# One core: the quantised feed-forward stage moved into the block of the attention stage, with its first tiles between the last attention outputs

**Trace summary.** How to read it: one execution, slowest core, us unless ns; L and a number is a source line. 1 busy time by engine, 2 the same in 40 slices (tenths; PEclk the granted TensorE clock), 3 DMA queues, 4 the chain that set the end, 5 groups by cost and what they waited for, 6 DMA issues and landing times. The chain is left out here.

```text
span 1054.9 us, 20422 instructions
## 1 busy us (share of the span) xinstructions
PE 903.5 (86%) x6970; PEld 467.6 (44%) x6970; DVE 724.6 (69%) x1540; ACT 605.0 (57%) x878; POOL 207.0 (20%) x273
## 2 busy tenths in 40 slices
PE   3239855899999998999999999999526999999996
PEld 3138833454454543544544445433113445545542
DVE  6876676857677775777767777674227788888882
ACT  6835456556555654555546565456114777777775
POOL 0059430000011110101011101001011343343330
PEclk9569968799899999999999999999877999999999
DMA  5193099523343532443535335321251121321211
GB/s 184 29 350 140 2 305 303 171 79 118 88 137 117 148 111 86 141 129 94 154 92 145 115 93 148 95 93 52 94 188 72 41 60 60 87 62 60 70 61 40
DMA packets 78600, 121.62 MB, mean 115 GB/s; under 512 B 10624, under 2 KB 44224, under 8 KB 77504
## 3 DMA queue, kind: packets, MB, share of 16 engines
q1 hardware_dynamic: 71936, 107.71, 33.0%
q10 hardware_dynamic: 6592, 12.98, 3.7%
HBM read 81.79 MB, written 38.54 MB: 114 GB/s over the span
## 5 line engine op out<-in xcount | busy, mean ns | idle before, releaser
L1171 DVE TENSOR_REDUCE attention_mx<-attention_R 128x1 f32<-128x320 f32 x640 | 282.6, 483 | 153.0 <-PE attention_R L727 150.1
L1002 ACT ACTIVATE attention_pr<-attention_ST 128x640 f32<-128x640 f32 x160 | 112.6, 705 | 108.6 <-PE attention_ST L747 107.3
L727 PE MATMUL attention_R<-attention_ks,attention_qs 96*128 96x320 bf16 x640 | 154.5, 311 | 22.7 <-DVE attention_mx L1171 13.6
L1002 ACT ACTIVATE room<-attention_ST 128x640 f32<-128x640 f32 x160 | 112.6, 705 | 99.9 <-PE attention_ST L747 95.7
L747 PE MATMUL attention_ST<-attention_qs,attention_ks 98*128 98x320 bf16 (+1 forms) x768 | 143.8, 307 | 0.6 <-ACT room L1002 0.6
L727 PEld LDWEIGHTS attention_R<-attention_ks,attention_qs 96*128 96x128 bf16 x640 | 55.3, 98 | 148.8 <-DVE attention_mx L1171 80.6
L1120 POOL TENSOR_TENSOR attention_qp<-attention_rr,attention_qp 128x320 bf16<-128x320 f32 x40 | 33.0, 825 | 359.9 <-ACT attention_qp L977 359.9
L806 PE MATMUL attention_PJ<-attention_xT,wqT 128*128 128x320 f32 x256 | 95.5, 473 | 6.1 <-DVE attention_rr L1164 4.6
L1186 DVE RECIPROCAL room<-room 128x80 f32<-128x80 f32 x128 | 80.8, 639 | 9.8 <-DMA room<-outs_scratch 9.8
L1429 PE MATMUL ffn_PG<-gT,ffn_xqT 128*128 128x512 bf16 x320 | 85.5, 391 | 2.1 <-issue 1.2
L1598 DVE SCALAR_TENSOR_TENSOR ffn_hid<-ffn_PU,ffn_sc,ffn_sg 128x512 f32<-128x512 f32 x80 | 59.9, 749 | 35.6 <-ACT ffn_sg L1522 34.2
(11 more groups left out here) (222 smaller groups left out, 1477.0 us busy)
## 6 DMA issues: line engine op xcount, KB each, us to landing
attention_qs<-parts_scratch SPq DMA_DIRECT2D x192, 80.0 KB, 2.7
outs_scratch<-room SPq DMA_DIRECT2D x32, 320.0 KB, 2.5
parts_scratch<-attention_qp SPq DMA_DIRECT2D x40, 240.0 KB, 2.3
room<-in_L_ffn_w_down_dram SPq DMA_DIRECT2D x8, 1024.0 KB, 6.5
room<-outs_scratch SPq DMA_DIRECT2D x32, 160.0 KB
attention_aT<-outs_scratch SPq DMA_DIRECT2D x32, 160.0 KB
ffn_ha<-h_scratch SPq DMA_DIRECT2D x20, 256.0 KB, 3.5
ffn_hf<-h_scratch SPq DMA_DIRECT2D x20, 256.0 KB, 2.9
```

What stands on the lines that cost most here:

```text
L727: mm(R[:, k, 0:SEQ], qsf[p][0:KR, 128 * t:128 * t + 128], ks[par][0:KR, 2 * p + t // 10, :], start=True, stop=True).then_inc(c_m.sem, 1)
L1002: nc.scalar.activation(pr[p % 2][:, unit // 2, 2 * (unit % 2):2 * (unit % 2) + 2, :], ST[n % 2][:, :, 0:SEQ], ACT.Exp).then_inc(c_e.sem, 1)
L1171: nc.vector.reduce_max(mx[p % 2][:, t:t + 1], R[:, t % 2, 0:SEQ], axis=AX.X).then_inc(c_mr.sem, 1)
```

**Timings so far.**

| | before |
|---|---|
| median of 3 runs | 1061.35 us (1055.13 to 1064.49) |
| profiled execution: time, span | 1056.66 us, 1054.9 us |
| TensorE matmul busy | 903.5 us (86%) |
| VectorE busy | 724.6 us (69%) |
| ScalarE busy | 605.0 us (57%) |
| GpSimd busy | 207.0 us (20%) |
| mean granted TensorE clock | 0.926 |

**Task.**

```python
h = concatenate([ssm_kernel(log_dt, B_ri, inv_A_real, A_imag, x, 512), txt], axis=1)   # 8 x 320 x 512
h = h + attention(layernorm(h), Wq, Wk, Wv, Wo, bo)     # 32 heads of 16, 8 key/value heads
h = h + ffn(layernorm(h), w_gate, w_up, w_down)

def qlinear(x, w):                                       # the three products of the feed-forward stage
    ws = mean(abs(w)) + 1e-5;  wq = clip(round(w / ws), -1, 1)
    xs = max(abs(x), axis=-1) / 127 + 1e-5;  xq = clip(round(x / xs), -128, 127)
    return (xq @ wq.T) * xs * ws
ffn = qlinear(silu(qlinear(x, w_gate)) * qlinear(x, w_up), w_down)    # 512 -> 2048 -> 512
```

**Patch.** The feed-forward stage has no block of its own any more: its code stands behind the last batch in the block of the attention stage, and its buffers are parts of the attention buffers (in PSUM too). In the last attention batch the down weights are loaded in eight halves of 128x1024, rounded on ScalarE behind the units of DOWN_ROUND, clipped on VectorE behind the units of DOWN_QUANT, and turned by transposing DMAs from the queue of SyncE. The rows of the first two tiles are loaded during the last group of the last batch. The step after the last batch is replaced: the last two groups of outputs are inverted on VectorE inside the steps of tiles -1 and 0, and the last three output projections stand between the gate and up products of tile 1. The functions of a tile are otherwise those of before. An excerpt:

```diff
+        DOWN_ROUND = ((0, 3), (0, 6), (1, 5), (1, 7), (2, 2), (2, 4), (2, 8), (3, 1))
+        DOWN_QUANT = ((0, 5), (0, 8), (1, 7), (1, 9), (2, 4), (2, 6), (3, 1), (3, 3))
+        NTI, HID, HALF = NB * SEQ // 128, 2048, 1024
+        dst_ = [carve(HALF) for _ in range(3)]
+        bias = carve(L)
+        hqT = [P["room"][:, at[0] - L - 3 * HALF + HALF * i:at[0] - L - 3 * HALF + HALF * (i + 1)].bitcast(BF16)
+               .rearrange("p (k t) -> p k t", k=16) for i in range(2)]
+        dT = [qp[:].rearrange("p n s t -> p (n s t)")[:, 0:8 * L].rearrange("p (k f) -> p k f", k=8),
+              xw[:, 0:4 * L].bitcast(BF16).rearrange("p (k f) -> p k f", k=8)]
+        dqb = [xw[:, 4 * L + L * i:5 * L + L * i].bitcast(BF16) for i in range(2)]
...
+        ha, hf, hc, sg, oo = [[p0[:, (2 * k + i) * L:(2 * k + i + 1) * L] for i in range(2)] for k in range(5)]
...
+        hid = [p1[:, HID * i:HID * (i + 1)] for i in range(2)]
+        hq = [p1[:, 2 * HID + HALF * i:2 * HID + HALF * (i + 1)].bitcast(BF16) for i in range(2)]
...
+        PG, PU = [[t[:, i, :] for i in range(2)] for t in ST]
+        PX = R[:, 0, :].bitcast(BF16).rearrange("p (c t) -> p c t", c=8)
+        PH = [t.bitcast(BF16).rearrange("p (c t) -> p c t", c=8) for t in (R[:, 1, :], OA[:])]
+        PD = PJ
...
+        def tiles(eng, tile):
+
+
+            with eng.Fori(0, (NTI - 4) // 2) as i:
+                for u in range(2):
+                    tile(i * 2 + 2 + u, i + 1, u, lambda d: True)
+            for t in range(NTI - 2, NTI + 2):
+                tile(t, t // 2, t % 2, lambda d: 0 <= t + d < NTI)
+
+        def first(tile, t, *between):
+
+            tile(t, t // 2, t % 2, lambda d: 0 <= t + d < NTI, *between)
+
...
-            for b in range(NB - 3, NB + 1):
+            for b in range(NB - 3, NB):
...
+                def load_half(n):
+                    if n >= 3:
+                        sp.wait_ge(s_dq, n - 2)
+                    r, h = n // 2, n % 2
+                    sp.dma_start(dst_[n % 3], I["w_down"][128 * r:128 * r + 128, HALF * h:HALF * h + HALF]).then_inc(s_dl[n % 3], 16)
+
+                def transpose_half(n):
+                    r, h = n // 2, n % 2
+                    sp.wait_ge(s_dq, n + 1)
+                    if n == 0:
+                        wait(sp, c_pj, c_pj.this(NB - 1))
+                    sp.dma_start(dT[h][:, :, 128 * r:128 * r + 128], dqb[n % 2], transpose=True).then_inc(s_dt[n % 2], 16)
+
...
+                def tile(t, half, par, has):
+                    if has(2):
+                        wait(sp, c_xq, c_xq.this(t))
+                        load_rows(t + 2, par)
+                    if has(-2):
+                        wait(sp, c_o, c_o.this(t - 2))
+                    if has(0):
+                        sp.dma_start(hf[par], h1d[bass.ds(t * 128, 128), :]).then_inc(cf[par].sem, 16)
+                    if has(-2):
+                        sp.dma_start(out[bass.ds((t - 2) * 128, 128), :], oo[par]).then_inc(co[par].sem, 16)
+
                 def step(b, par, has):
+                    last = not has(1)
                     for p in range(NP):
+                        if last and p == 0:
+                            for n in range(3):
+                                load_half(n)
+                            sp.dma_start(bias, I["bo"].partition_broadcast(128)).then_inc(s_bo, 16)
...
+                        if last and p:
+                            for n in ((0, 1), (2, 3), (6, 7))[p - 1]:
+                                transpose_half(n)
+                                if n < 4:
+                                    load_half(n + 3)
...
+                        if last and p == 2:
+                            for n in (4, 5):
+                                transpose_half(n)
+                                if n == 4:
+                                    load_half(7)
+                        if last and p == 3:
+                            wait(sp, c_av, c_av.this(b, 6))
+                            wait(sp, c_hs, c_hs.this(b - 2))
+                            wait(sp, c_hsm, c_hsm.this(b - 2))
+                            for t in range(2):
+                                load_rows(t, t)
...
+                load_outputs(NB - 1, 1, 2, True)
+                store_outputs(NB - 1, 3)
+                load_residual(NB - 1, 1)
+                load_outputs(NB - 1, 1, 3, True)
+                first(tile, 0)
+                first(tile, 1)
+                store_tails(NB - 1)
+                store_h1(NB - 1)
                 wait(sp, c_hs, c_hs.this(NB - 1))
                 wait(sp, c_hsm, c_hsm.this(NB - 1))
+                tiles(sp, tile)
+                for c in co:
+                    wait(sp, c, c.this(NTI // 2 - 1))
...
+                def tile(t, half, par, has, between=lambda n: None):
+                    if has(0):
+                        wait(pe, c_xe, c_xe.this(t))
+                        gate_up(t, par, 0)
+                        between(0)
+                    if has(-2):
+                        down(t - 2, par, 1)
+                    if has(0):
+                        for n in (1, 2):
+                            gate_up(t, par, n)
+                            between(n)
+                    if has(-1):
+                        transpose_hidden(t - 1, 1 - par, 0)
+                    if has(0):
+                        gate_up(t, par, 3)
+                    if has(1):
+                        transpose_rows(t + 1, 1 - par)
+                    if has(-1):
+                        if not has(-2):
+                            wait(pe, c_h1, c_h1.this(NB - 1))
+                            for q in s_dt:
+                                pe.wait_ge(q, 64)
+                        down(t - 1, 1 - par, 0)
+                        transpose_hidden(t - 1, 1 - par, 1)
+
+                def project_tile(k):
+                    for c in range(4):
+                        project_out(NB - 1, 1, k, c, False)
+
+                for gp in range(2):
+                    for ch in range(3):
+                        weighted(NB - 1, 1, 3, gp, ch, False)
+                first(tile, -1)
+                first(tile, 0)
+                first(tile, 1, project_tile)
+                tiles(pe, tile)
+
...
+                            if not has(1) and (p, unit) in DOWN_ROUND:
+                                round_half(DOWN_ROUND.index((p, unit)))
+                def round_half(n):
+                    act.wait_ge(s_dl[n % 3], 16 * (n // 3 + 1))
+                    nc.scalar.activation(dst_[n % 3], dst_[n % 3], ACT.Identity, scale=P["inv"][:, 2:3], bias=P["cst"][:, 0:1]).then_inc(s_dr, 1)
...
+                for gp in range(2):
+                    copy_outputs(NB - 1, 3, gp)
+                nc.scalar.activation(P["acc"][:, 0, 0:1], P["cst"][:, 2:3], ACT.Silu)
...
+                pool.wait_ge(s_bo, 16)
+                first(tile, -2)
+                normalise(NB - 1, 1, 2)
+                first(tile, -1)
+                normalise(NB - 1, 1, 3)
+                first(tile, 0)
+                first(tile, 1)
+                tiles(pool, tile)
...
+                def quantise_half(n):
+                    dve.wait_ge(s_dr, n + 1)
+                    if n >= 2:
+                        dve.wait_ge(s_dt[n % 2], 16 * (n // 2))
+                    q = dqb[n % 2]
+                    nc.vector.tensor_scalar(q, dst_[n % 3], ROUND, 1.0, ALU.subtract, ALU.min).then_inc(s_dqm, 1)
+                    dve.wait_ge(s_dqm, n + 1)
+                    nc.vector.tensor_scalar(q, q, -1.0, None, ALU.max).then_inc(s_dq, 1)
...
+                def tile(t, half, par, has, between=lambda n: None):
...
+                        between(n)
...
+                def invert_all(p):
+                    for k in range(4):
+                        invert(NB - 1, p, k)
+
+                def add_tile(n):
+                    if n == 0:
+                        add_tails(NB - 1)
+                    elif n < 3:
+                        add_residual(NB - 1, n - 1)
+
+                first(tile, -2)
+                first(tile, -1, lambda n: n == 2 and invert_all(2))
+                first(tile, 0, lambda n: n == 2 and invert_all(3))
+                first(tile, 1, add_tile)
+                tiles(dve, tile)
```

More of the change, by code:

```diff
@@ L456, in last, with attention_phase @@
         return b * self.n + (self.n if k is None else k)
[L459 to L468, removed]
+def attention_phase(nc, I, P, h0d, xhd, D_, h1d, out):
     HEADS, KVH, D, GRP = 32, 8, 16, 4
@@ L492, in attention_phase @@
         os_ = [carve(2, SEQ) for _ in range(2)]
-        xT = m.sb("xT", [128, 4, SEQ + TAIL])
+        xw = m.sb("xw", [128, 4 * (SEQ + TAIL) + 3 * L])
+        xT = xw[:, 0:4 * (SEQ + TAIL)].rearrange("p (c t) -> p c t", c=4)
         sn = [carve(SEQ) for _ in range(2)]
         vt = [m.sb(f"vt{i}", [128, 3, KVH, 32]) for i in range(2)]
-        xb = m.sb("xb", [128, 3, L])
+        xb = xw[:, 4 * (SEQ + TAIL):].rearrange("p (s l) -> p s l", s=3)
```

(160 more changed lines are left out.)

260 lines of the change are left out of this document (15 added, 245 removed).

**Forecast.** The prediction took a chain of latencies, not an engine, to bound the kernel around the seam between the stages. Its sum was 1061.35 - 41 + 5, about 1025 us, range 1012 to 1040 us.

**Outcome.** The kernel now needs 3.1% less time.

The changed kernel takes 1027.82 us (median of 4 runs, 1026.8 to 1029.01) beside 1062.7 us (1055.13 to 1064.49) for the kernel before: a ratio of 0.9685, 95% interval 0.9636 to 0.9735. The profiled executions are 1026.8 and 1056.66 us long, with spans of 1025.0 and 1054.9 us. So the traces account for 29.9 us; the rest of the 34.9 us between the medians lies in the scatter of the kernel before, whose profiled execution was one of its quicker ones.

What follows compares the result with a forecast made beforehand.

Steps and rivals of the forecast that it cites:

- following tile 0 and tile 1 in order: Seam from last weighted values to tile 2: first gate product near 752 us, tile 2 starting about 41 us earlier.
- The price in the last batch: Last attention batch: eight halves cost ScalarE about 1.05 us and VectorE about 1 us each; charged 5 us.
- The row that it leaned on: Last batch, scores and exponentials alternating: TensorE already busy 21.44 of 22 us, given for the 5 us charge.
- The rival: Last batch: eight transposing DMAs at 15 us each, 50 of 120 us hidden; about 1090 us; slower by over 1% 0.04.
- both terms: The 41 us saved between the last weighted values and tile 2, and the 5 us charged in the last batch.

**Why the prediction was right, and which term was off.**

- **The main cause.** The kernel is faster because the stretch between the last weighted values of attention and tile 2 of the feed-forward stage, a chain of latencies before, shrank from 82.93 us to 40.85 us, by 42.1 us. The prediction read 41 us from it, by following tile 0 and tile 1 in order. That step held, not only in its sum: counted from the end of the last weighted values, it put the first gate product at 5.4 us and tile 2 at 41 us, and they came at 4.1 us and 40.1 us.
- **What the 42.1 us are made of.** With the first tiles put back behind the last outputs, and all else left as changed, the kernel took 1048.0 us, and this stretch 60.59 us. So 19.7 us are the interleaving. The other 22.3 us were not told apart by runs but by comparing that kernel's trace with the trace of before, and their causes are argued, not shown. From the first gate product to tile 2 there were 14.1 us less (23.78 us beside 37.91 us): tile 0 no longer shares VectorE, ScalarE and TensorE with the down weights, whose clips of 1.22 to 2.27 us stood among its work on VectorE, and a table load of ScalarE of 1.28 us ahead of its first Silu now comes during the last outputs. Between the last residual sum and the first gate product there were 7.0 us less (11.88 us beside 18.85 us), where the border between two blocks had been: 5.0 us of it passed before the first rows were asked for, with the wait for the last stores among them, and 2.0 us behind that, where GpSimd waited for a bias that was fetched behind these rows. In the last outputs there were 1.2 us less.
- **The price in the last batch.** The term that was off in size: the prediction charged 5 us for rounding and clipping in the last batch. From the store of the sixth batch's rows, ahead of the last batch, to the last weighted values the changed kernel took 72.57 us and the kernel before 61.96 us, so the price was 10.6 us. With no preparation of the down weights at all these 72.57 us fell to 60.75 us; with its DMAs alone they were 63.06 us. The prediction's durations were about right (1.1 us for a clip of a half that was put at 1 us, 1.24 us for a rounding that was put at 1.05 us), but no step led from them to 5 us, and there was no term for a slower clock. The row that it leaned on, 720 to 742 us, shows the groups without row maxima, with VectorE busy for 5.07 of 22 us; in the 20 us ahead of them, with row maxima, VectorE was busy for 14.60 us, and behind the clips in that part of the program TensorE's holes of 1.35 and 1.27 us opened.
- **Which engine makes that price.** The clips on VectorE are enough for it: with clipping but no rounding the 72.57 us became 72.71 us (1028.11 us for the kernel). With rounding but no clipping they became 67.75 us (1021.69 us). The two don't add up: leaving out the clips saves 4.8 us, leaving out the roundings nothing. In the first two groups of the last batch VectorE still takes row maxima, two buffers deep; a clip of 1.1 us in between leaves TensorE idle for about 1.3 us and delays the shifts.
- **The clock behind it.** After these holes TensorE's granted clock was 0.66 from 720 to 740 us, where before it was 0.98, and the same projections took 2.07 us instead of 1.12 us. The Trainium skill, page "TensorE: Matmul & The Clock Gate", section "Part 1: The HAM clock gate (the "warmup" mystery)", says that the clock has two levels, 1.2 and 2.4 GHz, and follows how busy the engine has been; the trace agrees as far as the ratio 2.07 to 1.12 goes. About the same 400 products kept TensorE busy for 5.1 us longer than before (62.28 us beside 57.18 us), and it was idle for 5.5 us longer (10.29 us beside 4.78 us): about half of the 10.6 us is slower products, the other half idle time. With clipping alone, in the third group, from its first weighted values at 726.57 us to those of the fourth at 744.63 us, 18.06 us passed, beside 12.85 us before (718.79 to 731.64 us), with no row maxima left to delay. The products in it are the same, and their busy times add up to 19.2 us beside 13.6 us, so these 5.2 us are slower products. No run kept the clips and the full clock, so what the price would be there is open.
- **The rival.** The prediction feared that the transposing DMAs, of which no row told, hold up VectorE and the queue, at a guessed 15 us each. They took 1.2 to 1.4 us of SyncE's queue each and landed in 3.3 us at the median, and without them the kernel took 1028.77 us, no less than with them.
- **The net of the move.** If the 14.1 us in tile 0 are all due to the down weights, moving their preparation saved 14.1 us there and cost 10.6 us in the last batch: about 3.5 us. The rest of the gain is the interleaving, the border and the bias.

The time, 1027.82 us, lay 2.8 us from the forecast of 1025 us. With both terms as measured the same sum, 1061.35 - 42.1 + 10.6, gives about 1030 us. That the forecast came so near is in part luck, since the sum starts from a kernel before that scattered from 1055.13 to 1064.49 us: the forecast was a saving of 36 us, the medians differ by 34.9 us, the two traces by 29.9 us, and beside the later medians of the kernel before, 1057.4 and 1056.42 us, the saving is about 29 us.

**What to carry to other kernels.**

At a border between two stages, follow the first tile's chain in order and compare it with the steady tile: what lies between is what there is to win, and here about half of what was won, 19.7 of 42.1 us, came from the order of the first tiles alone. Work that is moved into a loop where two engines hand small buffers to and fro can cost more than its duration on the engine that hands over: here 8.9 us of clips cost about 10 us with the slow clock behind them, while eight roundings on the other engine, 9.9 us in all, cost 4.7 us by themselves and nothing beside the clips. Before moving it, look for the part of the loop where that engine's hand-over has ended: here the third and fourth groups, which have no row maxima. All eight clips placed there were not tried.

**What the runs showed of the hardware.**

A transposing DMA from SBUF to SBUF of 128x1024 bf16 (256 KB) landed about as soon as a plain load of rows from DRAM, but held SyncE's queue about three times as long. Its two groups after, by line, with the time to landing:

```profile
L724 SPq DMA_TRANSPOSE attention_qp<-attention_xw x4: 1271/1309/1370, 710.1 to 744.5; - x4
L724 SPq DMA_TRANSPOSE attention_xw<-attention_xw x4: 1231/1240/1247, 712.2 to 746.6; - x4
...
DMA to landing us min/median/max: 3.1/3.3/4.7
```

and the loads of rows of 256 KB after, from the list of DMA issues (KB each, median us to landing):

```profile
room<-h_scratch SPq DMA_DIRECT2D x40, 256.0 KB, 3.0
```

The transposes landed in 3.3 us at the median (3.1 to 4.7), the loads in 3.0 us. In the queue a transpose took 1.23 to 1.37 us, and a load of a tile's rows 0.33 to 0.46 us. The Trainium skill, page "Advanced Engine Details and Errata", section "X-Bar Transpose (TRN2)", says that transposing DMAs are as fast as regular ones; these rows agree for the time to landing.

TensorE went on at a low clock behind idle times of little over 1 us. The window from 720 to 740 us with clipping but no rounding, and then with no preparation (start, end and length; busy us and instructions of TensorE, its weight loads, VectorE, ScalarE and GpSimd; granted clock, share of the DMA engines, GB/s):

```profile
720.00:740.00 20.00, 16.87 (x82) 4.91 (x81) 10.70 (x23) 8.05 (x14) 2.00 (x4) 0.60 0.47 133
```

```profile
720.00:740.00 20.00, 19.22 (x149) 6.75 (x149) 5.19 (x10) 12.86 (x21) 2.83 (x6) 1.00 0.21 68
```

The first has 82 products in 16.87 busy us at a clock of 0.60, the second 149 in 19.22 us at 1.00; they are not quite the same products, since the second kernel is ahead by then. With clipping alone TensorE stood idle for 1.26 us and 1.19 us at 721.5 and 725.4 us, and the weighted values at 726.57 and 732.89 us took 2.36 us each. In the kernel before no idle time from 690.5 to 721 us was longer than 0.29 us, and still the first weighted values of the third group of the last batch took 2.32 us; but the next took 1.28 us. So the longer holes did not bring the low clock alone: it fell without them too, and with them it stayed low for longer.
